# Reordered transfers and waits, a group norm centred by TensorE, and query scores in two bank pairs, in a four-layer RWKV and attention kernel

**Profile.** One profiled execution on the slowest core, in us unless ns is written; L12 is line 12 of the kernel. 1 busy time (PEld: TensorE's weight loads), 2 busy tenths in 40 slices (PEclk: granted clock), 3 DMA queues, 4 the chain that ended last, 5 costly groups with the idle time before them and its releaser, 6 DMA issues.

```text
span 723.9 us, 9358 instructions
## 1 busy us (share of the span) xinstructions
PE 616.4 (85%) x3680; PEld 382.5 (53%) x3680; DVE 465.4 (64%) x583; ACT 290.4 (40%) x428; POOL 222.3 (31%) x249
## 2 busy tenths in 40 slices
PE   4798897789969899898899996988977789878887
PEld 2344445456835556554567763444455467555554
DVE  3526969986656676766144548078699776546664
ACT  2322041133627665556545432311411426456442
POOL 2242864421223222211124418037544211222000
PEclk9899998979979999999899999899999899999999
DMA  8600000000686556530000040000000004666610
GB/s 332 268 1 0 1 0 1 1 0 5 165 225 144 134 132 134 133 68 2 1 1 1 11 176 3 0 1 0 1 0 1 1 4 131 123 152 155 153 36 29
DMA packets 15986, 49.37 MB, mean 68 GB/s; under 512 B 2572, under 2 KB 7310, under 8 KB 13360
## 3 DMA queue, kind: packets, MB, share of 16 engines
q1 hardware_dynamic: 15944, 48.79, 25.2%
HBM read 31.61 MB, written 16.99 MB: 67 GB/s over the span
## 4 chain that ended last, share of the span: by engine, by line
PE 57%; DVE 28%; DMA 6%; ACT 4%; issue 3%; SPq 2%; POOL 0%; DVEq 0%; ACTq 0%
PE PS L730 7%; PE PS L585 6%; PE PS L586 5%; DMA stacks<-mask_rows 5%; DVE mx L1389 4%; PE PS L929 4%; DVE PS L1191 4%; PE PS L885 4%; PE PS L943 3%; PE PS L647 3%; PE PS L843 3%; PE PS L910 3%; PE PS L853 2%; DVE xm L1161 2%; DVE sx L1206 2%
## 5 line engine op out<-in xcount | busy, mean ns | idle before, releaser
L1389 DVE TENSOR_REDUCE mx<-PS 128x2 f32<-128x1024 f32 (+1 forms) x96 | 117.3, 1222 | 65.4 <-PE PS L885 37.8
L1697 ACT ACTIVATE probs<-PS 128x1024 f32<-128x1024 f32 x96 | 98.4, 1025 | 85.0 <-PE PS L910 84.2
L929 PE MATMUL PS<-probs,vp 128*32 128x256 f32 x768 | 52.9, 395 | 0.0
L704 PE MATMUL PS<-vhi,sel 128*128 128x512 f32 x64 | 38.6, 603 | 16.6 <-DVE xc L1206 4.9
L1906 POOL CAST mxs<-mx 128x8 fp32r<-128x8 f32 x32 | 6.2, 192 | 151.0 <-DVE mx L1389 150.9
L1191 DVE TENSOR_TENSOR PS<-PS,kS 128x512 f32<-128x512 f32 x64 | 43.6, 687 | 9.4 <-PE PS L707 9.2
L1835 POOL TENSOR_TENSOR xm<-xm,xaP 128x1024 f32<-128x1024 f32 x20 | 44.7, 2248 | 14.5 <-DVE xm L1161 14.4
L885 PE MATMUL PS<-stacks 49*128 49x512 f32 x128 | 33.2, 514 | 15.1 <-DVE mx L1389 14.6
L910 PE MATMUL PS<-stacks 51*128 51x256 f32 x384 | 41.1, 293 | 5.0 <-ACT probs L1697 4.5
L1843 POOL TENSOR_TENSOR sq<-sq,rr 128x512 f32<-128x512 f32 x16 | 20.4, 1278 | 81.1 <-DVE sq L1206 81.1
L585 PE MATMUL PS<-xm,wr 128*128 128x512 f32 x72 | 37.9, 607 | 5.3 <-DVE xm L1161 4.4
(11 more groups left out here) (207 smaller groups left out, 1380.3 us busy)
## 6 DMA issues: line engine op xcount, KB each, us to landing
stacks<-planes SPq DMA_DIRECT2D x16, 576.0 KB
planes<-split SPq DMA_DIRECT2D x8, 768.0 KB, 3.8
stacks<-planes SPq DMA_DIRECT2D x16, 384.0 KB
planes<-split SPq DMA_DIRECT2D x8, 512.0 KB, 3.2
wa<-in_wa SPq DMA_DIRECT2D x1, 3328.0 KB, 21.3
wr<-in_w SPq DMA_DIRECT2D x3, 1024.0 KB, 6.1
planes<-split SPq DMA_DIRECT2D x24, 128.0 KB, 3.2
planes<-split SPq DMA_DIRECT2D x8, 256.0 KB, 3.9
```

The costliest lines, as they stand in the source:

```text
L704: mm(PS[:, bank, :], R("spread", j), vhi[:, n], start=True, stop=False)
L929: last = mm(PS[32 * h:32 * h + 32, 4, (G % 2) * SEQ:(G % 2 + 1) * SEQ], vp[:, place, block + kt, head * VW:head * VW + 32], probs[:, G % 2 ...
L1389: v.tensor_reduce(out, got, AX_X, ALU.max).then_inc(s.max_ready, 1)
L1697: a(probs[:, G % 2, kk, t].rearrange("p e i q -> p e (i q)"), PS[:, 0:2, :], ACT.Exp)\
```

**Timings so far.**

- time, median of 3 runs: 727.19 us
- profiled execution, its own time: 725.96 us
- its span: 723.9 us
- TensorE matmul busy: 616.4 us (85%)
- VectorE busy: 465.4 us (64%)
- ScalarE busy: 290.4 us (40%)
- GpSimd busy: 222.3 us (31%)
- chain that ended last: PE 57%, DVE 28%, DMA 6%, ACT 4%, issue 3%
- second attention's steps with transfers: 626 to 695 us

**Computes.**

```python
# layers 0 and 2, after the recurrence has given out (32 heads of 8 channels)
og = out.reshape(b, l, h, s_)
m = og.mean(-1, keepdims=True)
va = ((og - m) ** 2).mean(-1, keepdims=True)
og = ((og - m) / jnp.sqrt(va + 1e-05)).reshape(b, l, e) * gn_w + gn_b
x1 = x + og * g @ Wo.T
...
x = x1 + rr * (kk @ Wfv.T)
...
# layers 1 and 3 (here 3)
scores = jnp.einsum('bhtd,bhsd->bhts', Q, K) * scale
scores = jnp.where(mask, scores, -inf)
attn = jax.nn.softmax(scores, axis=-1)
out = jnp.einsum('bhts,bhsd->bhtd', attn, V).transpose(0, 2, 1, 3).reshape(B, Tt, D)
return hidden_states + jnp.tanh(gate) * (out @ Wo.T)
```

**Patch.** Group norm: the constant matrix becomes the identity minus the head mean, so the first matmul yields centred values in PSUM; VectorE's subtract goes, ScalarE squares from PSUM and copies the centred values times gn_w to SBUF, and one VectorE multiply by the spread root replaces two. Query scores of steps 1 and 2 use banks 0 and 1 for every other unit. In `stack_terms` the mask row and the wait for the fixed rows come ahead of the planes; in the second attention sends and reads follow tables. The load of the next layer's first weights is issued earlier; the second attention's denominators are inverted between maxima, the last one a step later; GpSimd's mask conversion comes after its first projections; and the orders in which stages are mixed are adapted.

```diff
+SENDS, READS, LATE_SENDS = {0: 2, 4: 4, 8: 6}, {1: 2, 2: 3, 5: 4, 6: 5, 9: 6, 10: 7}, {1: 3, 5: 5, 9: 7}
...
-DVE_FINISH = (0, 1, 4, 4, 5, 7, 7, 7, 8, 10, 11, 11, 11, 12, 13, 15)
+DVE_FINISH = (4, 4, 5, 7, 7, 7, 8, 10, 11, 11, 11, 12, 13, 15)
...
+        def score_banks(k, u):
+            return 0 if k in (1, 2) and u % 2 == 1 else 2
...
             def stack_terms(at, n):
                 ...
-                for e in range(2):
-                    out = stack_rows(at)[64 * e:64 * e + TERM_ROWS, slot:slot + UNIT_STEPS]
-                    sp.dma_start(out..., planes[at][n, ...]).then_inc(signal, 16)
                 if n <= 1:
                     sp.wait_ge(s.fixed_rows, 64 * at + 32 * (n + 1))
                 if n == 0:
                     sp.wait_ge(s.aug_ready, at + 1)
                 out = stack_rows(at)[TERM_ROWS:P:64, slot:slot + UNIT_STEPS]...
                 sp.dma_start(out[:, :, 0:SEQ].bitcast(F32), mask_floats[...]).then_inc(signal, 16)
+                for e in range(2):
+                    out = stack_rows(at)[64 * e:64 * e + TERM_ROWS, slot:slot + UNIT_STEPS]
+                    sp.dma_start(out..., planes[at][n, ...]).then_inc(signal, 16)
...
+                if at == 0:
+                    wcut = [0, WOFF["r"], WOFF["o"], WCOLS]
+                    sp.wait_ge(s.w_ready, HALVES)
+                    sp.dma_start(wr[:, 0:wcut[1]], d["w1"][:, 0:wcut[1]]).then_inc(s.ld_w1, 16)
                 sp.wait_ge(s.y_ready, PLANES * (at + 1))
...
                 for k in range(ATT_STEPS):
                     wait_read(sp, at, "m", k)
                     (the shift rows of step k are issued here)
                     n = k // UNIT_STEPS + 2
-                    if n < STACK_UNITS:
+                    if at == 0 and n < STACK_UNITS:
                         if k % UNIT_STEPS == 0:
                             send_terms(at, n)
                         else:
                             stack_terms(at, n)
+                    if at == 1:
+                        if k in SENDS:
+                            send_terms(at, SENDS[k])
+                        if k in READS:
+                            stack_terms(at, READS[k])
+                        if k in LATE_SENDS:
+                            send_terms(at, LATE_SENDS[k])
...
                 (TensorE, finish)
-                    last = mm(PS[:, B, ...], K("head_mean"), part(vv, b)[:, c], start=True, stop=True)
-                last.then_inc(s.gmean_ready, 1)
+                    last = mm(PS[:, B, ...], K("head_centre"), part(vv, b)[:, c], start=True, stop=True)
+                last.then_inc(s.gcentred, 1)
...
                         (TensorE, query_score)
-                        if U >= 1:
-                            pe.wait_ge(s.max_ready, U)
+                        read = U - 1 if k in (1, 2) and (k, u) != (1, 0) else U
+                        if read >= 1:
+                            pe.wait_ge(s.max_ready, read)
...
                 (VectorE, finish)
-                dve.wait_ge(s.gmean_ready, ft + 1)
-                v.tensor_tensor(part(vv, b), part(vv, b), by_chunk(B), ALU.subtract).then_inc(s.gcentred, 1)
-                yield
...
                 dve.wait_ge(s.grstd_spread, ft + 1)
+                dve.wait_ge(s.gscaled, CH * (ft + 1))
+                v.tensor_tensor(part(vv, b), part(vv, b), by_chunk(B + 1), ALU.mult).then_inc(s.gnormed, 1)
+                dve.wait_ge(s.gnormed, ft + 1)
                 for c in range(CH):
-                    v.scalar_tensor_tensor(y, y, vcol(ly, "gn_w", c), by_chunk(B)[:, c], ALU.mult, ALU.mult)...
...
                 (ScalarE, finish)
-                a(part(sq, b), part(vv, b), ACT.Square).then_inc(s.gsquared, 1)
+                a(part(sq, b), by_chunk(B), ACT.Square).then_inc(s.gsquared, 1)
...
+                for c in range(CH):
+                    a(part(vv, b)[:, c], by_chunk(B)[:, c], ACT.Copy, scale=vcol(ly, "gn_w", c)).then_inc(s.gscaled, 1)
...
                     (VectorE, second attention)
                         maximum(0)
+                        summed = [sb for sb in range(BATCH - 1) if has(at, k, "sum", sb)]
+                        for sb in summed:
+                            invert(sb, (0,))
                         maximum(1)
+                        for sb in summed:
+                            invert(sb, (1,))
+                            split_inverse(sb)
```

More of the change, by code:

```diff
@@ L84 @@
 ASIZES = dict(q=CH * DIM, k=CH * DIM, v=CH * DIM, o=GROUPS * DIM, m1=CH * HID, m2=MT * DIM)
-CSIZES = dict(mean=P, eps=1, y_eps=1, token_pick=BLOCKS * P, head_mean=P, head_sum=P, reduce=2 * 32, ident=P,
+CSIZES = dict(mean=P, eps=1, y_eps=1, token_pick=BLOCKS * P, head_centre=P, head_sum=P, reduce=2 * 32, ident=P,
               head_pick=CH * P, any_pick=P, blocks=BLOCKS, head_var=CH * 32, sums=32, den_pick=P)
@@ L123 @@
           "two two two three three three begin")
-DVE_END = ("two three first two three two three two first three two three two two three two three two three three two three",
-           "two three first two three two three first two three two three two two three two three two three three two three "
+DVE_END = ("first two three two three two first three two three two two three two three two three three two three",
+           "first two three two three first two three two three two two three two three two three three two three "
            "begin")
-ACT_END = ("two three two three two begin two three begin three two begin three two two begin three three",
-           "two three two three two three two three begin two begin begin three two two begin three three")
-ACT_FIRST = 12
+ACT_END = ("two three two three two three two begin two three begin three two begin three two two begin three three",
+           "two three two three two three two three two three begin two begin begin three two two begin three three")
+ACT_FIRST = 14
 VCOLS = len(RWKV_VECS) * CH
@@ L234, in build @@
             ginverse_ready inverse_ready
-            gmean_ready gcentred gsquared gvar_ready gstd_ready grstd_ready grstd_spread gnormed zg_ready o_ready x1_ready
+            gcentred gsquared gvar_ready gstd_ready grstd_ready grstd_spread gscaled gnormed zg_ready o_ready x1_ready
             x2_ready fr_ready fk_ready rr_ready relu_ready kk_ready fv_ready fmul_ready x_out
@@ L340, in fill @@
             if i == 0:
-                return []
-            tail = {15: [("sum", 2)], 16: [("den", 2, 0), ("den", 2, 1)], 17: [("o", 2, 0, 0), ("o", 2, 0, 1)],
-                    18: [("o", 2, 1, 0), ("o", 2, 1, 1)]}
+                early = {16: [("sum", 2)], 17: [("den", 2, 0), ("den", 2, 1)], 18: [("o", 2, 0, 0), ("o", 2, 0, 1)]}
+                return [("sum", old)] if inside and g == 0 and old >= 0 else early.get(k, [])
+            tail = {18: [("o", 2, 1, 0), ("o", 2, 1, 1)]}
             last = [("dg", k - ATT_STEPS)] if 0 <= k - ATT_STEPS < GROUPS else []
@@ L346, in fill @@
                 return tail.get(k, []) + last
-            rows = {0: [(old >= 0, ("sum", old)), (more, ("q", b + 1, 0)), (more, ("k", b + 1, 0, 0))],
+            rows = {0: [(more, ("q", b + 1, 0)), (more, ("k", b + 1, 0, 0))],
                     1: [(old >= 0, ("den", old, 0)), (old >= 0, ("den", old, 1)), (more, ("q", b + 1, 1)),
@@ L457, in _ @@
             sp.dma_start(X[:, CH:], d["x"][:, CH:]).then_inc(s.ld_x1, 16)
-            ccut = COFF["head_mean"]
+            ccut = COFF["head_centre"]
             sp.dma_start(con[:, P:ccut], d["con"][:, P:ccut]).then_inc(s.ld_pick, 16)
@@ L507, in stack_terms @@
                 signal, _ = stacked_all(at, n)
-                for e in range(2):
-                    out = stack_rows(at)[64 * e:64 * e + TERM_ROWS, slot:slot + UNIT_STEPS]
-                    sp.dma_start(out.rearrange("p s t x -> p (s t x)").bitcast(F32),
-                                 planes[at][n, :, 64 * e:64 * e + 64].rearrange("a (d q) x -> d a (q x)", q=4))\
-                      .then_inc(signal, 16)
                 if n <= 1:
@@ L520, in stack_terms @@
                   .then_inc(signal, 16)
+                for e in range(2):
+                    out = stack_rows(at)[64 * e:64 * e + TERM_ROWS, slot:slot + UNIT_STEPS]
+                    sp.dma_start(out.rearrange("p s t x -> p (s t x)").bitcast(F32),
+                                 planes[at][n, :, 64 * e:64 * e + 64].rearrange("a (d q) x -> d a (q x)", q=4))\
+                      .then_inc(signal, 16)
             for at in range(2):
@@ L542, in _ @@
                 stack_terms(at, 1)
-                if at == 0:
-                    wcut = [0, WOFF["r"], WOFF["o"], WCOLS]
-                    sp.dma_start(wr[:, 0:wcut[1]], d["w1"][:, 0:wcut[1]]).then_inc(s.ld_w1, 16)
                 for k in range(ATT_STEPS):
@@ L737, in finish @@
                 for c in range(CH):
-                    last = mm(PS[:, B, c * SEQ:(c + 1) * SEQ], K("head_mean"), part(vv, b)[:, c], start=True, stop=True)
-                last.then_inc(s.gmean_ready, 1)
```

(33 more changed lines are left out.)

**Estimate beforehand.** The bound was taken to differ by stage in a chain of short TensorE, VectorE and ScalarE steps. Terms -2.7 - 1 - 2 - 5.5 + 3 + 2 - 1 = -7.2 us gave 720 us, range 711 to 733 us.

**Outcome.** The edit cost 1.5% of the run time.

The kernel after takes 737.02 us (median of 4 runs, 736.83 to 740.0) against 727.65 us before in the same comparison: a ratio of 1.0147, 95% interval 1.0104 to 1.0189, slower by about 10 us. The profiled execution took 740.0 us, its span is 738.2 us, 14.3 us more than the span before.

What follows compares the result with a forecast made beforehand.

Steps and rivals of the forecast that it cites:

- The tables: Second attention's transfers: odd units read a step earlier, three of six read waits go, -5.5 us; late sends before shift rows, +2 us.
- Late planes: Second attention: unit 1's planes, issued behind the fixed rows' wait, land about 3 us after the step needing them, +3 us.
- Group norm: VectorE's 0.675 us subtract goes in eight batches: -2.7 us for four inside a recurrence, -1 us for four in layers' tails.
- Score banks: First attention's query scores: two bank pairs remove the wait at seven maxima, half already filled with projections, -2 us.
- small moves: Small moves in the tail of the attention: -1 us.
- The rival named in the prediction: Strictly ordered queue: shift rows cost 12 us, not 2; time 730 us, or 734 without the norm's saving; slower overall given 0.25.

**Why the prediction was wrong.**

The prediction was 720 us, a gain of 7 us; the kernel took 737.02 us against 727.65, a ratio of 1.0147 (1.0104 to 1.0189). Main cause: two reorderings of the transfers, each of which costs more than the forecast gain. The first is the tables, the new order of the second attention's sends and reads. The second is the late planes: of the first two units (a unit is the split queries and keys of two steps) the planes are read only behind the wait for the fixed rows, in both attentions. With the tables taken out alone, the changed kernel took 725.6 us (ratio to before 0.9944); with the planes put ahead of that wait alone, 727.38 us (0.996); with both put back, 714.87 us (0.9805). The tables added to the kernel before gave 740.76 us (1.0138). So the tables cost 1.4 to 2.0%, 10 to 15 us, the late planes 1.4 to 1.9%, 10 to 14 us, and the rest of the change gains 2.0%, some 14 us.

1. **The tables: counted as -5.5 us for three waits that go and +2 us for shift rows (the small transfers that bring each group's maxima into the stack) behind late sends. This step failed, in sign.** The first half held: apart from unit 1, the waits of TensorE for reads fell from six of 11.3 us to two of about 4.6 us. The second half was mis-sized seven times over: eight waits for shift rows, 14.5 us, and slower matmuls with them. The reads of the odd units, a step early, first make SyncE wait for the send, and then the next shift rows are in flight beside them: 6.6 us from issue to use instead of 2.4 us. With only those three reads put back a step, these waits fell to 5.5 us and the time to 729.62 us (1.0002). The waits for reads came back with it (18.9 us, unit 1 included, instead of 10.8), so the two kinds of wait were traded for each other, and most of the gain stands in the matmuls of steps 3 to 15 (60.2 us instead of 66.8).

2. **The clock was not in the sum at all.** In steps 3 to 15 of the second attention TensorE's granted clock was 0.97 before and 0.81 after, and the same matmuls took 66.8 us instead of 54.2: 12.6 us of the 19.0 us that these steps grew. With the tables added to the kernel before, 6.0 of the 10.9 us by which these steps grew were slower matmuls. Waits are followed by stretches at half clock. The kernel after, at its step 3, in the view by stretch (stretch, its length, busy time and count of PE, PEld, DVE, ACT, POOL, granted clock of TensorE, DMA share, GB/s):

```profile
611.00:617.00 6.00, 5.59 (x35) 4.06 (x34) 4.80 (x4) 3.85 (x9) 2.85 (x6) 1.00 0.08 18
617.00:623.00 6.00, 0.21 (x1) 0.00 (x0) 0.69 (x1) 0.18 (x1) 0.70 (x3) 0.84 0.97 230
623.00:630.00 7.00, 6.54 (x26) 4.47 (x26) 2.45 (x2) 2.30 (x3) 0.39 (x2) 0.50 0.30 79
```

   A granted clock of 1.00 (2.4 GHz), a wait of 5.8 us, then 7 us at 0.50 (1.2 GHz). The eight matmuls for v that stand in step 3, in the timeline of the kernel after, in that of the kernel before, and in that of the kernel with both orders put back, behind a wait of 2.3 us:

```profile
626.35 3.78 PE L865 MATMUL PS<-wa,C 128*128 128x256 f32 x8
```

```profile
629.16 1.99 PE L853 MATMUL PS<-wa,C 128*128 128x256 f32 x8
```

```profile
613.64 0.50 PE L897 MATMUL PS<-stacks 49*128 49x256 f32 x4 [2.32 <-DMA stacks<-mask_rows]
...
616.69 3.78 PE L858 MATMUL PS<-wa,C 128*128 128x256 f32 x8
```

   So the slow matmuls do not need the two orders: with both put back, those of steps 3 to 15 took 58.9 us at a granted clock of 0.87, 4.7 us more than before, and the second attention as a whole took 109.6 us against 108.9.

   The Trainium skill, "TensorE: Matmul & The Clock Gate", section "What's actually happening", says that the array's clock is throttled by default and that activity releases it; the trace agrees, with 0.50 behind the wait and 1.00 again from 636 to 644 us. No experiment changed the clock by itself, so how the loss divides between waiting and clock is read from the profile alone.

3. **Late planes: counted as +3 us. The mechanism was right, the size was not: 10 to 14 us.** The planes of unit 1, which step 3 needs first, wait for the fixed rows, issued at 609.06 and answered at 615.14, and land near 623, 5.8 us after TensorE wants them, because by then TensorE is earlier than before. Left out was the first attention, where the same order makes a wait of 3.1 us. Comparing the profiles of two kernels that differ in this order alone (both without the tables: 723.8 us with the planes late, 712.8 with them early), of 11.0 us some 2 lie in the first attention, 4.7 between the second attention's fixed rows and its step 3, 2.5 in steps 3 to 15 and 1.5 behind them. The half clock behind step 3 accounts for little of it: it is there with the planes early too, and the matmuls of steps 3 to 15 took 58.9 instead of 60.2 us. With only the planes put back, the kernel gained 1.9%.

4. **Group norm: counted as -2.7 us in the recurrences and -1 us in the tails; the profile shows -1.5 and 0.** The second half's recurrence of each RWKV layer, from its first outer product to its end, shrank by 0.73 us (53.72 to 52.99 us in the first layer). In the tail the multiply by the spread root comes 8.12 us after the last sum of the recurrence both before and after: TensorE fills the time with the feed-forward of batch 1, so the subtract was not on the path there.

5. **Score banks and small moves: counted as -2 and -1 us.** They, with all the rest, gave more, and about half of it where nothing was counted. With both transfer orders put back, the layer between the attentions (from the load of the second attention's weights to the second attention's last fixed rows) takes 180.1 us in place of 187.3, and 5.3 us of that lie in its projections, which had no term in the prediction; GpSimd's mask conversion of 3.6 us no longer stands ahead of them, and one more projection goes ahead of the second half's first product. Which of the two gave it was not tried. The first attention, from its second fixed rows to the next weights' load, took 210.6 us in both kernels that have its planes early and the rest of the change, against 214.7 in the kernel before and 217.8 in the kernel before with the tables, whose first attention is the same: 4 to 7 us less. How the score banks, the earlier load and the adapted orders share it was not tried.

6. **The rival named in the prediction** was that each shift row waits out a read and a send, for 12 us instead of 2, if the queue serves strictly in order. The 12 us were about right (14.5), the reason was at most a part of it: with the shift rows issued by ScalarE on its own queue the waits for them were still 12.0 us in all, a pair whose issue ran from 0.6 us ahead of a read into it took 5.9 us, and the kernel took 732.29 us. The Trainium skill, "DMA: Bandwidth & Descriptors", section "Queues, rings and completion order", says that SyncE's and ScalarE's queues have rings on the same 16 DMA engines, and that a semaphore's increment lands only after all earlier writes of its DMA engine, across its queues. The trace agrees so far as that a second queue did not get the small transfer past the read.

**What to carry to other kernels.**

Before a large transfer is moved earlier, look which small, urgent transfer will now be issued behind or beside it, and price that one's delay on the path; another issuing queue did not take it away here. A new wait of TensorE can cost twice, since TensorE may come out of it at half clock (here behind waits of 2.3 and of 5.8 us), so price it with the slow matmuls behind it. Undo the parts of a bundled change one by one: here two losses of 1.4 to 2.0% each hid a gain of 2.0%.

**What the runs showed of the hardware that was not expected.**

- A pair of transfers of 4 KB is in use 2.4 us after its issue begins when it is issued whole ahead of a read of 768 KB, even with that read right behind it, and 5.2 to 6.6 us after when it is issued behind the read or the send of a unit; issued together with the read, from another queue, it took 5.9 us.
- The last fixed rows, two transfers of 72 KB, each into three partitions, take 5.5 us from the end of their issue (609.62 to 615.14), nearly as long as a unit of 768 KB (616.96 to 623.01).
- The longest wait does not tell the clock. In steps 3 to 15 the granted clock was 0.97 in the kernel before and 0.87 in the kernel with both orders put back, both with waits for transfers of up to 3.1 us; it was 0.80 with the planes put back (waits of up to 3.3 us) and 0.81 in the kernel after (up to 4.4 us).
